# A cross-interaction tower on one core: ScalarE's two blocks first in every slot, VectorE's second, and the first multiply-add with ScalarE's product as addend

### Which function is being tuned?

```
e = stack([tbl_f[ids[:, f]] for f in 39 fields])      # 512 x 39 x 16
x0 = xk = e
for W in (f0, f1, f2):                                 # three cross layers, 128 maps each
    z   = einsum('bfd,bgd->bfgd', x0, xk)              # all pairs of fields and maps
    cur = einsum('bpd,pm->bmd', z.reshape(b, f * g, d), W)
    outs.append(cur); xk = cur
z = sum(concatenate(outs, axis=1), axis=-1)            # 512 x 384
h = relu([z, dense] @ W_top1 + b_top1)
h = relu(h @ W_top2 + b_top2)
y = h @ W_top3
```

### Which lines change?

In TensorE's program the four blocks of a slot change order: the two odd blocks, ScalarE's, are computed first (`v < 2`), the two even ones, VectorE's, after them; each keeps its PSUM bank. The waits of all three engines are renumbered to match. VectorE's first operation on a tile becomes a multiply-add whose addend is ScalarE's first product, the first 128 columns of the tile's first scaled block; GpSimd's first add leaves these columns out, and ScalarE waits for the earlier tile's use of them before it writes them again. The places of the contraction in TensorE's program (behind the second block, for the product formed after the slot before) and of the pair products in VectorE's program stay as they are.

```diff
@@ gpsimd: add
-                if step < 3:
+                if step == 0:
+                    nc.gpsimd.tensor_tensor(s[1][..., M:4 * M], s[0][..., M:4 * M], s[1][..., M:4 * M],
+                                            ALU.add).then_inc(pool_added, 1)
+                elif step < 3:
                     nc.gpsimd.tensor_tensor(s[step + 1], s[step], s[step + 1], ALU.add).then_inc(pool_added, 1)
@@ scalar: scale
-                act.wait_ge(y_ready, UNITS * G + 4 * s + 2 + tt + 1)
+                act.wait_ge(y_ready, UNITS * G + 4 * s + tt + 1)
...
+                if ja == 0 and not (first and gi == 0 and p == 0):
+                    act.wait_ge(fma_done, FMAS * G + FMAS // 2 * (p - 1) + 2 * FPB)
@@ vector: fma
-                    dve.wait_ge(y_ready, UNITS * G + 4 * s + tt + 1)
+                    dve.wait_ge(y_ready, UNITS * G + 4 * s + 2 + tt + 1)
...
                 if f == 0:
-                    nc.vector.tensor_scalar(acc, y, e_col, None, ALU.mult).then_inc(fma_done, 1)
+                    dve.wait_ge(act_scaled, SCALED * G + 10 * p + tt + 1)
+                    nc.vector.scalar_tensor_tensor(out=acc, in0=y, scalar=e_col, in1=scaled[:, tt, 0:M], op0=ALU.mult,
+                                                   op1=ALU.add).then_inc(fma_done, 1)
@@ tensor: layer2
-                p, j, tt = u // 20, (u % 20) // 2, u % 2
-                if not (first and gi == 0 and u < 4):
-                    if j % 2 == 0:
-                        before = u // 4 - 1 if u >= 4 else SLOTS - 1
-                        pe.wait_ge(fma_done, FMAS * (G if u >= 4 else G - 1) + fma_count(before, FPB - 1, tt))
+                s, v, tt = u // 4, u % 4, u % 2
+                p, j = s // 5, 2 * (s % 5) + (v < 2)
+                if not (first and gi == 0 and s == 0):
+                    if v < 2:
+                        pe.wait_ge(act_scaled, SCALED * G + 2 * (s - 1) + tt + 1)
                     else:
-                        pe.wait_ge(act_scaled, SCALED * G + 10 * p + j - 2 + tt)
+                        before = s - 1 if s else SLOTS - 1
+                        pe.wait_ge(fma_done, FMAS * (G if s else G - 1) + fma_count(before, FPB - 1, tt))
...
-                y = l2_ps[:, u % 4, 0:NF[j] * M]
+                y = l2_ps[:, (v + 2) % 4, 0:NF[j] * M]
```

### Where does the old version spend its time?

How to read it: one execution, slowest core, us unless ns; L and a number is a source line. 1 busy time by engine, 2 the same in 40 slices (tenths; PEclk the granted TensorE clock), 3 DMA queues, 4 the chain that set the end, 5 groups by cost and what they waited for, 6 DMA issues and landing times.

```text
span 726.2 us, 10405 instructions
## 1 busy us (share of the span) xinstructions
PE 655.0 (90%) x2792; PEld 489.2 (67%) x2792; DVE 486.4 (67%) x1513; ACT 395.5 (54%) x1319; POOL 534.1 (74%) x547
## 2 busy tenths in 40 slices
PE   0589959898998999999998999999998999999997
PEld 0267637576675777777775767777776777777777
DVE  3478648666685767766785866767676676767560
ACT  2056617475564647474564746555574655656560
POOL 6789938969696887877787786877789675565650
PEclk9999979999999999999999999999998999999999
DMA  6543821221212121211222122131212212000000
GB/s 198 130 123 88 268 74 47 69 59 28 86 30 86 41 76 49 68 58 20 82 41 76 47 69 58 22 95 28 75 47 69 58 17 95 19 1 6 0 1 1
DMA packets 76942, 45.46 MB, mean 63 GB/s; under 512 B 57665, under 2 KB 60609, under 8 KB 76627
## 3 DMA queue, kind: packets, MB, share of 16 engines
q1 hardware_dynamic: 71762, 43.51, 21.1%
q0 software_dynamic: 5120, 1.29, 2.5%
HBM read 41.49 MB, written 1.97 MB: 60 GB/s over the span
## 4 chain that ended last, share of the span: by engine, by line
PE 50%; POOL 16%; DMA 12%; SPq 10%; DVE 6%; issue 5%; ACT 1%; DVEq 0%; POOLq 0%
PE l_ps L564 11%; PE l_ps L566 10%; PE l_ps L565 10%; PE l_ps L549 8%; POOL e_g L272 6%; POOL scaled L293 5%; DVE xd L449 5%; DMA e_dram<-e_g 4%; DMA e_g<-in_table,idx_all 4%; SPq L201 4%; PE g_ps L577 3%; SPq L204 3%; DMA tq<-e_dram 3%; PE z_ps L585 3%; POOL scaled L295 3%
## 5 line engine op out<-in xcount | busy, mean ns | idle before, releaser
L355 ACT ACTIVATE scaled<-l_ps,ebd 128x128 f32<-128x128 f32 x1216 | 332.4, 385 | 265.6 <-PE l_ps L566 245.3
L449 DVE SCALAR_TENSOR_TENSOR xd<-l_ps,ebd,xd 128x128 f32<-128x128 f32 x1216 | 348.9, 344 | 142.2 <-PE l_ps L566 137.7
L564 PE MATMUL l_ps<-w1h,x1h 128*128 128x512 f32 (+1 forms) x640 | 322.6, 504 | 39.5 <-DVE xd L449 37.2
L293 POOL TENSOR_TENSOR scaled<-scaled 128x512 f32<-128x512 f32 x192 | 243.1, 1288 | 133.7 <-ACT scaled L355 133.3
L565 PE MATMUL l_ps<-w1l,x1h 128*128 128x512 f32 (+1 forms) x640 | 250.7, 392 | 0.0
L566 PE MATMUL l_ps<-w1h,x1l 128*128 128x512 f32 (+1 forms) x640 | 250.7, 392 | 0.0
L564 PEld LDWEIGHTS l_ps<-w1h,x1h 128*128 128x128 f32 x640 | 122.3, 191 | 98.3 <-DVE xd L449 44.4
L272 POOL DMA_INDIRECT e_g<-in_table,idx_all x160 | 155.9, 975 | 32.3 <-issue 15.4
L565 PEld LDWEIGHTS l_ps<-w1l,x1h 128*128 128x128 f32 x640 | 123.0, 192 | 42.1 <-issue 25.4
L549 PE MATMUL l_ps<-shifted,w 120*128 120x512 f32 x224 | 121.2, 629 | 27.1 <-DVE shifted L418 27.1
L566 PEld LDWEIGHTS l_ps<-w1h,x1l 128*128 128x128 f32 x640 | 121.8, 190 | 25.2
(11 more groups left out here) (55 smaller groups left out, 179.8 us busy)
## 6 DMA issues: line engine op xcount, KB each, us to landing
shifted<-e_dram SPq DMA_DIRECT2D x112, 240.0 KB
base<-e_dram SPq DMA_DIRECT2D x16, 240.0 KB
e_g<-in_table,idx_all POOLq DMA_INDIRECT x160, 2.5
gs<-in_f SPq DMA_DIRECT2D x1, 2496.0 KB, 11.5
w<-in_f SPq DMA_DIRECT2D x1, 2496.0 KB, 12.5
eblk<-ebd SPq DMA_DIRECT2D x128, 10.0 KB
e_dram<-e_g SPq DMA_DIRECT2D x16, 80.0 KB
tq<-e_dram SPq DMA_DIRECT2D x64, 16.0 KB
```

The costliest lines, as they stand in the source:

```text
L293: nc.gpsimd.tensor_tensor(s[step + 1], s[step], s[step + 1], ALU.add).then_inc(pool_added, 1)
L355: last = nc.scalar.activation(scaled[:, 2 * ja + tt, i * M:(i + 1) * M], l2_ps[:, 2 + tt, i * M:(i + 1) * M], ACT.Copy, scale=ebd[:, gi, t ...
L449: nc.vector.scalar_tensor_tensor(out=acc, in0=y, scalar=e_col, in1=acc, op0=ALU.mult, op1=ALU.add).then_inc(fma_done, 1)
L564: nc.tensor.matmul(y, xh, w1h[:, rows], start=True, stop=False)
```

### What were the times without the change?

| | |
|---|---|
| median of three runs | 727.59 us (727.31 to 729.19) |
| the profiled execution's own time | 727.98 us |
| its span | 726.2 us |
| mean granted TensorE clock | 0.978 |
| PE busy | 655.0 us (90%), 2792 matmuls |
| VectorE busy | 486.4 us (67%) |
| ScalarE busy | 395.5 us (54%) |
| GpSimd busy | 534.1 us (74%) |

### Faster or slower?

New time over old: 1.1266, so slower.

The changed kernel takes 819.17 us at the median (819.09 to 819.77, four runs) against 727.45 us before (four runs, the three known ones among them): 12.7% slower, ratio 1.1266 (95% interval 1.1231 to 1.1302). The profiled execution spans 818.0 us, where the one before spanned 726.2 us: 91.8 us more. Its mean granted clock is 0.992, against 0.978 before, so the clock has no part in the loss; it hides a little of it.

The account below looks back on a forecast made before the run. TensorE was taken to bound the kernel, busy 41.8 of 42.5 us. From 727.6 us, 101 for product waits and 7 for ScalarE's copy, less 25 given back, were summed to 810; predicted 808 us, range 775 to 840.

Parts of the forecast that it names:

- The waits for the product: TensorE's wait at each contraction for VectorE's pair product: 1.1 us, 1.3 without layer-3 matmul, 0.54 less before G; 101 us in all.
- What was given back: VectorE's wait for transposed squares (37.6 us) and most TensorE waits behind it shrink, as ScalarE's products come earlier: 25 us.
- ScalarE's side: ScalarE's copy of x1, now ahead of blocks already waiting, may cost 0.5 us a group, 7 us.
- The clock: A lower granted clock in a TensorE with more gaps could add time; no size given.
- The addend: GpSimd's narrower first add is off the path; no time counted for it.
- The rival: VectorE's product still arrives before TensorE reaches the contraction, so waits go: about 705 us; faster 0.04, same 0.02.

### Why was the prediction right?

The prediction said 808 us, slower, and the kernel took 819.17: the direction and the main mechanism held, and one cost was missing from the sum. The main cause is that TensorE reaches the contraction of the next group's layer 1 before VectorE has made its pair product. TensorE works through its program in order (in the slot of 481.51 it stood idle for 0.98 us with the next block's matmuls behind the contraction), the contraction stayed behind the second block of a slot, and the product stayed behind VectorE's multiply-adds; but VectorE's blocks now come last in the slot, so two blocks of time lie between them and the contraction and not four. It shows as 94 more waits, 88.2 us, plus 23.2 us more of busy time in TensorE. Moving only the product ahead of the multiply-adds took the changed kernel from 819.2 to 713.7 us; moving only the contraction two blocks earlier in TensorE's program, with the block order untouched, took the kernel before from 726.3 to 830.2 us.

- **The waits for the product** were forecast at 1.1 us a contraction with layer-3 matmuls, 1.3 without, and 0.54 less where a G matmul (the first matmul of layer 3, on `xd`) follows the slot, 101 us in all. Idle time measured was 0.85 to 0.99 us with layer-3 matmuls, mostly 1.10 to 1.32 without, and 0.43 and 0.66 behind a G matmul; in three groups of the changed kernel (a group without layer-3 matmuls, one with, one with the MLP's), waits in total, times, longest:

```profile
PE l_ps L556 <- DVE shifted L423: 6.9, 7, 1.3
PE l_ps L556 <- DVE shifted L423: 5.1, 7, 1.0
PE l_ps L556 <- DVE shifted L423: 4.9, 3, 2.9
```

  against 7.8, 6.3 and 4.1 us forecast. Over the groups, 7 x 6.9 + 6 x 5.1 + 2 x 4.9 = 89 us, which the trace has as 88.2. The 13 us that seem to be missing are mostly a matter of counting. The forecast took distances from start to start (2.69 us of VectorE's work less 1.61 us of TensorE's), but idle time is counted from the end of the block before, and a fed contraction starts 0.16 us before that end. In one slot the contraction started 1.38 us behind the block's last matmul (480.13 to 481.51), where a fed one starts 0.23 behind it (425.15 to 425.38): 1.15 us late, against 1.1 forecast. Added to 88.2, 94 x 0.16 us make 103 us (an estimate) against 101: this term was right to 2 us.
- **The restart was missing from the sum.** After such a wait the contraction adds 1.12 us to TensorE's busy time and not 0.86. Of the 0.26 us, 0.16 are the lost overlap with the block before, which the forecast's distances contain. The other 0.10 they do not: the first weight load, formerly done under the block before, starts with the matmul, and the next block starts 0.56 us behind the contraction and not 0.46. 0.26 us at 94 contractions are 24 us, and the busy time rose by 23.2. This is the step that was left out: waits and restart together are 111 us, 10 more than forecast, and 94 x 0.10 us of late weight load are 9 of them (an estimate). The forecast's own terms (727.6 + 101 + 7 - 25) make 811 us, of which it named 808 without giving a reason for the difference. The Trainium skill's page "TensorE: Matmul & The Clock Gate" (section "Step-by-step: what each phase is for") says that TensorE pulls weight loads ahead of matmuls under way; the trace agrees while TensorE is fed (load at 425.15, matmul at 425.38) and shows no such lead at a contraction that waits for its product (both at 481.51).
- **What was given back**, because VectorE no longer waits for the transposed squares ahead of its multiply-adds, was forecast at 25 us and came to 27.1: TensorE's waits for multiply-adds fell from 37.2 to 10.1 us, VectorE's wait for the transposed squares from 37.6 to 1.2. With the product moved, and the whole kernel at 713.7 us, the latter was still 6.6. So the longer groups aren't needed for most of it. Left are ScalarE's earlier products, and with them earlier gathers and stores, VectorE's later question for the squares, and the addend, which shortens GpSimd's adds; these weren't tried apart.
- **ScalarE's side** was forecast at 7 us for the copy of x1 ahead of waiting blocks; the waits for ScalarE and for x1's low half rose by 5.3 and 2.3 us. A part of this is the slower join (VectorE's add of GpSimd's sum) ahead of the low half, which the forecast didn't have: with the joins moved the waits for the low half fell from 3.8 to 1.5 us.
- **The clock** was feared to fall with more gaps. The mean granted clock was 0.992 against 0.978 although TensorE was busy for 83% and not 90% of the span. What TensorE did around a fall fits this. In both kernels every stretch at the lower level, 1.2 GHz, between 100 and 700 us stands beside a single wait of 2.8 to 3.6 us: five in the kernel before, for multiply-adds, and two of 2.9 us in the changed kernel, for a product. The waits of about 1 us, seven in most groups, left it at 2.4 GHz. The stretches at 1.2 GHz before (first fence) and after (second); a row has its length, TensorE's busy time (matmuls) and the granted share of the full clock, then DMA's:

```profile
...
141.70:145.10 3.40, 3.40 (x8) 0.50 0.46 153
...
sum 30.60, PE 24.35; mean PE 4.06
```

```profile
...
395.80:399.20 3.40, 3.40 (x12) 0.50 0.26 72
...
sum 13.60, PE 12.96; mean PE 4.32
```

  Successive matmuls of a block start 0.43 us apart there (141.81 and 142.24) and 0.23 apart at the upper level (141.08 and 141.31). So the changed kernel got back some 5 us, an estimate, which hide as much of the restarts in the busy time.
- **The addend**, with its narrower first add on GpSimd, was held to be off the path: without it the changed kernel took 817.7 us.
- **The rival**, a product that still comes in time and 705 us, is what the kernel does once the product is moved: 713.7 us. Block order and addend together have a gain of their own, 1.7% against the kernel before (726.3 us in those runs), which the untouched place of the product hid under a loss of 105.5 us. The move of the product doesn't bring it: made to the kernel before, it cost 1.6% (737.6 us).

### What carries over to other kernels?

When the order of a producer's work changes, list everything else that stands in the same in-order queue and waits for what follows from it: here a contraction that wasn't edited lost half of its distance, four blocks to two, because its distance is counted in blocks behind the producer. Compute the distance from the last input to the consumer in us (here 2.69 us of VectorE against 1.61 us of TensorE) and compare it with the slack in the rows. Count both from start to start, add to a wait on TensorE the later start of what follows (0.10 us here), and measure a reorder again after moving the dependent work along with it.

### What did the runs show of the hardware that was not expected?

VectorE's join, in which it adds GpSimd's sum to its own, reads two SBUF tiles and writes one, 128 x 256. Its time went from 0.415 to 1.208 us at the median, up to 2.2. In the new order 30 of the 32 joins start while an add of GpSimd's is under way. Timeline of the changed kernel, and GpSimd's first add of the two alone:

```profile
291.06 2.17 POOL L298 TENSOR_TENSOR scaled<-scaled 128x384 f32<-128x384 f32 x2 [1.31 <-ACT scaled L360]
291.40 0.96 DVE L464 TENSOR_TENSOR xd<-xd,xp 128x256 f32<-128x256 f32 x1
```

```profile
291.06 1.01 POOL L298 TENSOR_TENSOR scaled<-scaled 128x384 f32<-128x384 f32 x1 [1.31 <-ACT scaled L360]
```

and of the kernel before, where it met a gather:

```profile
426.95 0.95 POOL L272 DMA_INDIRECT e_g<-in_table,idx_all  x1 [0.16 <-POOL scaled L293]
427.40 0.41 DVE L457 TENSOR_TENSOR xd<-xd,xp 128x256 f32<-128x256 f32 x1
```

Meeting an add isn't enough; what counts is who starts first. With the block order untouched and only the contraction two blocks earlier, 31 of the 32 joins overlap an add, but each starts 0.08 to 0.23 us ahead of it. The joins keep their 0.42 us there, and the add pays, with 1.50 us where the next one takes 1.29:

```profile
442.29 0.42 DVE L457 TENSOR_TENSOR xd<-xd,xp 128x256 f32<-128x256 f32 x1
442.37 1.50 POOL L293 TENSOR_TENSOR scaled<-scaled 128x512 f32<-128x512 f32 x1 [1.50 <-ACT scaled L355]
```

```profile
443.82 1.29 POOL L293 TENSOR_TENSOR scaled<-scaled 128x512 f32<-128x512 f32 x1
```

The products and multiply-adds, which read PSUM for one operand, kept their 681 and 344 ns whether GpSimd was adding or not. The Trainium skill's page "SBUF — State Buffer" (section "SBUF: two separate sides") says that VectorE, in an operation with two SBUF inputs, and GpSimd take a shared port in turn, each for a whole instruction; the traces agree that whoever starts first holds the other up. They differ a little in size: the join that started at 291.40 ended about 0.3 us behind GpSimd's first add (292.36 and 292.07), a little less than its 0.41 us alone. With the changed kernel's two joins of a group moved behind the first multiply-add of the next slot the median fell to 0.774 us only: 15 joins took 0.41 to 0.43 us, and the 17 that still started inside an add 0.77 to 1.07.
